# ScalarE's row fetches: three early ones in layer one, a third chunk of each tile in layer two

### Which function is being tuned?

```python
def gnn0(x, edge_index, W, b):          # row = src, col = dst, plus self loops
    norm = deg_inv_sqrt[row] * deg_inv_sqrt[col]
    xl = x @ W + b
    return segment_sum(norm[:, None] * xl[col], row, num_segments=N)

def gnn1(x, edge_index, ...):           # attention, softmax over the edges of each dst
    h = x @ W
    e = leaky_relu((h @ att_src)[src] + (h @ att_dst)[dst], 0.2)
    e = exp(e - segment_max(e, dst)[dst])
    alpha = e / (segment_sum(e, dst)[dst] + 1e-16)
    return segment_sum(h[src] * alpha[:, None], dst, num_segments=N) + bias

x = layernorm(x + gnn0(x, ...))
x = layernorm(x + gnn1(x, ...))
```

### What was edited?

In layer one ACT's part of the first three chunks that are fetched row by row (31, 63, 95) comes ahead of its copies for the second sort; SyncE's order stays. In layer two ACT fetches the third chunk of tiles 1 to 24 row by row, each after it has scaled the chunks of the tile before and cast the indices of the tile after; GpSimd leaves that chunk out, and `soften` waits for it too, since `SIDE` is now 3.

```diff
...
 
             return IBASE[k - 1] + U0 * CUTS[k - 1][PARTS] if k > 1 else 0
 
-        def order_of(others):
-
-            items = [(max(consumed(c - RING0) if c >= RING0 else 0, sorted_at(k)) + 24, 1, n)
+        def order_of(others, early):
+
+            items = [(max(consumed(c - RING0) if c >= RING0 else 0, sorted_at(k)) + (24 if n >= early else -1), 1, n)
                      for n, (k, c) in enumerate(ASIDE)]
             return [(kind, what) for key, kind, what in sorted(items + others)]
 
...
                     loads = [(IBASE[k - 2] + U0 * CUTS[k - 2][1] if k >= 2 else 0, 0, k) for k in range(1, len(PIECES))]
                     sp.wait_ge(s_yout[0], 16 * cdiv(STEPS, 2))
                     sp.wait_ge(s_yout[1], 16 * (STEPS // 2))
-                    for rows, n in order_of(loads):
+                    for rows, n in order_of(loads, 0):
                         if rows:
                             fetch_aside(n)
                         else:
...
                     turns = [(IBASE[k - 1] + U0 * CUTS[k - 1][SPREAD + n] if k >= 2 else 0, 0, (k, n))
                              for k in range(1, len(PIECES)) for n in range(TURNS)]
                     waited = False
-                    for rows, n in order_of(turns):
+                    for rows, n in order_of(turns, 3):
                         if rows:
                             if not waited:
                                 act.wait_ge(s_yout[0], 16 * cdiv(STEPS, 2))
...
 
             return ROWS[t]
 
-        SIDE = 2
+        SIDE, BY_SP = 3, 2
 
         def by_pool(c):
 
...
 
         s_bias = sem("s_bias")
         s_sidx = sem("s_sidx")
+        s_aidx1 = sem("s_aidx1")
         s_side = sems("s_side_", 2 * SIDE)
         s_col = sem("s_col")
         s_xin = sems("s_xin_", LANES)
...
             taken = [0, 0]
             bias_bc = src_f
             side_idx = upto[:, :].bitcast(I32)
+            side_idx2 = side_idx[96:97, :]
 
             def room(words):
 
...
                     def beside(t, k):
                         c = START[t] + k
                         sp.dma_start(side_idx[0:1, :], src[c * P:(c + 1) * P].rearrange("(o l) -> o l", o=1)).then_inc(s_sidx, 16)
-                        sp.wait_ge(s_sidx, 16 * ((t - 1) * SIDE + k + 1))
+                        sp.wait_ge(s_sidx, 16 * ((t - 1) * BY_SP + k + 1))
                         for r in range(0, P, U1):
                             nodes = nc.values_load_multi_w_load_instructions(
                                 side_idx[0:1, r:r + U1], engines=[mybir.EngineType.SP], min_val=0, max_val=N - 1,
...
                         if 1 <= t < TILES - 1:
                             sources(t + 1)
                         if 1 <= t < TILES:
-                            sp.wait_ge(s_mm, max(1, START[t] + SIDE - 1 - RING + NB))
-                            for k in range(SIDE):
+                            sp.wait_ge(s_mm, max(1, START[t] + BY_SP - 1 - RING + NB))
+                            for k in range(BY_SP):
                                 beside(t, k)
                     sp.wait_ge(s_srct, TILES)
                     sp.dma_start(bias_bc[:, :], bias.rearrange("(o f) -> o f", o=1).broadcast_to([P, D])
...
                         n = rows_of(t)
                         act.wait_ge(s_srct, t + 1)
                         nc.scalar.copy(gidx[:, t % 2, 0:n], ps_p[:, 1, 0:n]).then_inc(s_idx1, 1)
+
+                    def beside(t):
+                        c = START[t] + BY_SP
+                        act.dma_start(side_idx2[0:1, :], src[c * P:(c + 1) * P].rearrange("(o l) -> o l", o=1)
+                                      ).then_inc(s_aidx1, 16)
+                        act.wait_ge(s_aidx1, 16 * t)
+                        act.wait_ge(s_mm, max(1, c - RING + NB))
+                        for r in range(0, P, U1):
+                            nodes = nc.values_load_multi_w_load_instructions(
+                                side_idx2[0:1, r:r + U1], engines=[mybir.EngineType.Activation], min_val=0, max_val=N - 1,
+                                skip_runtime_bounds_check_because="they are numbers of nodes")[1]
+                            for u in range(U1):
+                                act.dma_start(ring[r + u:r + u + 1, SLOT[t] + BY_SP, :], hx[bass.ds(nodes[u], 1), :]
+                                              ).then_inc(s_side[2 * BY_SP + t % 2], 16)
 
                     for t in range(2):
                         convert(t)
...
                         if t + 2 < TILES:
                             convert(t + 2)
                             indices(t + 2)
+                        if t + 1 < TILES:
+                            beside(t + 1)
 
                     def weigh(s):
                         act.wait_ge(s_raw, s + 1)
```

### What does the profiler show before the change?

The page is one execution under the profiler, slowest core; times in us unless marked ns, Lnnn a source line. Parts: engine busy times, 40 slices in busy tenths (PEclk is TensorE's granted clock), DMA queues, the critical chain, the costliest instruction groups (busy, mean ns, idle before and its releaser), DMA issues.

```text
span 8289.9 us, 168885 instructions
## 1 busy us (share of the span) xinstructions
PE 4792.9 (58%) x16160; PEld 3611.1 (44%) x16161; DVE 5189.0 (63%) x19010; ACT 1206.3 (15%) x3996; POOL 6119.8 (74%) x6415
## 2 busy tenths in 40 slices
PE   3374766765665666676615645645645654654655
PEld 3253554444444444454504434534434433443444
DVE  7668787687587587564625645645545655654668
ACT  2000000000000000000403113113213212212324
POOL 6757777777777777777677777777777777777774
PEclk6565655555655555565755555555555555555555
DMA  4212222222222222222422222222222222222232
GB/s 139 57 44 57 56 57 55 56 57 55 56 56 55 56 54 55 55 55 55 114 48 56 56 57 56 56 57 56 56 57 56 56 57 56 56 57 56 56 71 71
DMA packets 377960, 496.23 MB, mean 60 GB/s; under 512 B 145213, under 2 KB 275774, under 8 KB 376858
## 3 DMA queue, kind: packets, MB, share of 16 engines
q0 software_dynamic: 201696, 410.15, 21.3%
q1 hardware_dynamic: 142328, 68.72, 3.2%
q10 hardware_dynamic: 33090, 9.64, 0.5%
HBM read 456.75 MB, written 31.19 MB: 59 GB/s over the span
## 4 chain that ended last, share of the span: by engine, by line
issue 19%; PE 9%; ACT 8%; DVE 5%; POOL 3%; DVEq 3%; DMA 2%; SPq 1%; POOLq 0%; ACTq 0%
PE ps_a L1867 8%; ACT ring L1739 7%; POOL ring L1680 3%; DMA ring<-hx,gidx 2%; DVE oh L2120 2%; DVEq L2132 1%; DVE acc L2127 1%; SPq L1617 1%; DVEq L2127 1%; SPq L1613 0%; PE ps_r L1788 0%; DVEq L2158 0%; PE ps_s L1792 0%; DVE rv L2091 0%; DVE pm L2076 0%
## 5 line engine op out<-in xcount | busy, mean ns | idle before, releaser
L613 POOL DMA_INDIRECT ring<-yt,gidx x3028 | 2896.8, 957 | 981.1 <-issue 503.4
L1680 POOL DMA_INDIRECT ring<-hx,gidx x3077 | 2912.4, 946 | 941.5 <-issue 727.0
L1284 PE MATMUL ps_bank<-ring,oh 128*128 x7980 | 2309.8, 437 | 1068.6 <-DVE y L1015 472.4
L1284 PEld LDWEIGHTS ps_bank<-ring,oh 128*128 128x128 f32 x7980 | 1755.4, 287 | 1621.0 <-issue 1568.3
L1867 PE MATMUL ps_a<-ring,oh 128*128 x6444 | 1991.9, 488 | 360.9 <-DVE oh L2120 226.0
L1867 PEld LDWEIGHTS ps_a<-ring,oh 128*128 128x128 f32 x6444 | 1586.2, 307 | 766.7 <-issue 592.7
L1015 DVE TENSOR_TENSOR y<-y,ps_bank 128x128 f32 x3990 | 1146.3, 287 | 766.1 <-PE ps_bank L1284 674.6
L1008 DVE TENSOR_SCALAR oh<-iota_row,dloc 128x128 f32<-128x128 f32 x3990 | 1232.9, 311 | 253.5 <-PE ps_bank L1284 157.0
L2127 DVE SCALAR_TENSOR_TENSOR acc<-acc,fade,ps_a 128x130 f32 x3152 | 1102.9, 350 | 152.0 <-PE ps_a L1867 18.1
L2120 DVE TENSOR_SCALAR oh<-iota_row,dloc 128x128 f32<-128x128 f32 x3222 | 996.7, 309 | 272.9 <-PE ps_a L1867 207.4
L1739 ACT ACTIVATE ring<-ring,wcol 128x129 f32<-128x129 f32 x3125 | 918.3, 390 | 0.8
(11 more groups left out here) (287 smaller groups left out, 2188.9 us busy)
## 6 DMA issues: line engine op xcount, KB each, us to landing
ring<-yt SPq DMA_DIRECT2D x6208, 0.5 KB
ring<-yt ACTq DMA_DIRECT2D x6208, 0.5 KB
ring<-hx SPq DMA_DIRECT2D x6144, 0.5 KB
ring<-hx,gidx POOLq DMA_INDIRECT x3077
ring<-yt,gidx POOLq DMA_INDIRECT x3028
hx<-ring SPq DMA_DIRECT2D x25, 260.0 KB, 3.8
ring<-hx SPq DMA_DIRECT2D x25, 260.0 KB, 3.2
yt<-y SPq DMA_DIRECT2D x25, 256.0 KB, 2.4
```

What stands on the lines that cost most here:

```text
L613: pool.indirect_dma_start(ring[:, c % RING0, :], None, yt, bass.IndirectOffsetOnAxis(gidx[:, k % 2, at:at + 1], 0)).then_inc(s_get[c % LAN ...
L1284: pe.matmul(ps_a[u % BUF0][:, :], oh[:, u % BUF0, :], ring[:, bass.ds(slot, 1), :].rearrange("p o f -> p (o f)"), start=True, stop=True).t ...
L1680: pool.indirect_dma_start(ring[:, (c + OFF) % RING, :], None, hx, bass.IndirectOffsetOnAxis(gidx[:, t % 2, r:r + 1], 0)).then_inc(s_gath[n ...
```

### How long did it take before?

| what | value |
|---|---|
| time, median of 3 runs | 8289.37 us (8288.1 to 8294.38) |
| profiled execution: its own time, its span | 8291.65 us, 8289.9 us |
| GpSimd busy | 6119.8 us (74%) |
| VectorE busy | 5189.0 us (63%) |
| TensorE matmul busy | 4792.9 us (58%) |
| ACT busy (issues of DMA not counted) | 1206.3 us (15%) |
| first and last gather of layer one | start at 166.4 and 4029.2 us |
| first and last gather of layer two | start at 4197.7 and 8047.1 us |
| ACT idle before its first copy of the second sort (starts 266.53 us) | 103.26 us |

### What was predicted before the run?

GpSimd's gathers bound layer two before; after the change, a loop of window, cast, row fetch and softmax, about 166.8 us a tile. Terms: 8289 + 197 + 29 + 3 - 42 = 8476 us, range 8440 to 8540.

### What happened to the run time?

Slower: a run takes 1.8% more time than it did.

The changed kernel takes 8441.71 us (median of 4 runs, 8440.15 to 8443.97) against 8289.2 us: the ratio is 1.0183, 95% interval 1.0171 to 1.0195. The forecast was slower, 8476 us in 8440 to 8540; the time lies near the low end of that.

A forecast was written before the change was run, and what follows sets the result against it.

The forecast's parts named there:

- Gathers of GpSimd bind layer two before the change: Layer two, kernel before: GpSimd's 126 back-to-back gathers of 1.25 us each set a full tile's 157.5 us.
- ACT's rows land 9.4 us later than the old start of the softmax: Layer two: ACT's fetches behind the index cast make a loop of about 166.8 us, adding 197 us over some 21 full tiles.
- The prediction's own landing time: Layer two: ACT's rows are there at about 4824, where the softmax had begun at 4814.85.
- The tile of 112 chunks takes the loop too: Layer two, tile of 112 rows: 137.5 us of gathers give way to the loop, 29 us more.
- The last tile adds 3 us: Layer two, last tile: the change adds perhaps 3 us.
- What GpSimd saves by 24 gathers fewer is lost: Layer two: taking 24 gathers from GpSimd, worth 30 us if nothing else bound, gains nothing because GpSimd only waits.
- Layer one's early fetches give 42 us: Layer one: fetches in ACT's idle 103 us remove nearly all of GpSimd's 43.63 us stall, minus 42 us, never taken back.
- The rival, by which the change would have been faster: Layer two: ACT's rows go out in under 50 us, before the last gather; 8216 us; chance of faster 0.05.

### Why the prediction came out near the low end of its range

The measured outcome is 8441.71 us against 8289.2 us, slower by 152.5 us. The main cause: ACT's 128 row fetches for the next tile stood in its program behind the cast of indices that waits for the end of TensorE's window. Window, cast, fetches and softmax became a loop of 165.7 us a tile where GpSimd's gathers had set 157.6 us. With the fetches moved ahead of the cast, and nothing else altered, a tile took 156.4 us and the kernel 8228.99 us, 61 us less than before the change. The Trainium skill, DMA: Bandwidth & Descriptors, section "Anatomy of one DMA — SWDGE (gpsimd) path", says of DMAs in general that any semaphore wait happens on the issuing sequencer before dispatch. The trace agrees: the row fetches started 2.96 us behind the cast that ACT had waited for. It was not the ring that held them, for with the fetches moved ahead of the cast the first row went out about 46 us after a softmax had started.

The steps, as the prediction put them:

- Gathers of GpSimd bind layer two before the change, 126 of 1.25 us, 157.5 us a tile. Right: 157.56 us in the trace of before.
- ACT's rows land 9.4 us later than the old start of the softmax, in each of 21 full tiles, 197 us in all. The mechanism was right and the size was off, and this is the term that missed: 8.15 us a tile, 171.2 us in all. From the start of the cast on the prediction had 0.27 for the cast, 3.1 for the list of indices, 60 for the rows and 2 for the landing, 65.4 us, and the changed kernel's trace 2.86 + 59.77 + 1.87 = 64.5 us in the mean of 22 tiles. The list of indices is requested as the cast begins, not behind it, and the last row lands a little faster; the 2 us had no row of the trace behind them. The prediction's own landing time gives 9.2 us (4824.0 - 4814.85) and not the 9.4 that it used. The term is too large by 1.2 us a tile, 26 us in 21 tiles, most of the 34 us between forecast and result.
- The tile of 112 chunks takes the loop too, 29 us. Right: 28.1 us, 165.5 instead of 137.4.
- The last tile adds 3 us. Wrong, by little: it added nothing (-0.7 us).
- What GpSimd saves by 24 gathers fewer is lost, as it only waits. Right: GpSimd's longest wait for TensorE in layer two went from 0.3 to 12.1 us, and a tile shows 9.62 us of it in one piece.
- Layer one's early fetches give 42 us and nothing takes it back. Right: the kernel with layer one's part alone took 8251.08 us, 39.3 us less than before, and GpSimd's stall of 43.6 us went; with layer two's part alone a stall of 41.0 us was back and the kernel took 8480.16 us.
- Left out of the sum: 1.4 us at the first period, and 5.8 us behind the last softmax (231.5 instead of 237.3 us). The second lies between the start of the last softmax and the first matmul of its window, 22.9 us before and 16.5 us after. In the kernel before, a block of 17 additions on GpSimd (19.2 us) starts 0.7 us behind the start of that softmax, and VectorE's operation `gap<-qf,rv` takes 1.17 us beside them; in the changed kernel the block starts 9.9 us ahead of it, and the same operation, coming behind them, takes 0.28 us. Of the six kernels traced, the three in which ACT's fetches close the loop have 15.8 to 16.5 us for this stretch and 0.28 us for the operation, the other three 22.3 to 22.9 us and 1.17 us. That the additions slow VectorE is read from these traces; no run moved them alone.
- The rival, by which the change would have been faster, asked for 128 rows in under 50 us. They took 59.74 us. That they need not be faster, only earlier, was not in the prediction: the same 60 us of fetches did not lengthen the tile once they stood ahead of the cast.

Two runs speak against the number of small transfers as the cause. All 128 fetches in the other place left the tile at GpSimd's own 156.4 us (125 gathers). And with 112 of the rows fetched singly and the other 16 by one plain transfer of other rows, the period fell by 5.11 us, to 160.6, where ACT's issues got shorter by 5.4 us in the mean: nearly one for one, as a step of a loop does. Extra time in proportion to the number of transfers would have left 164.7 us.

The Trainium skill, Perfetto Trace Analysis, section DMA Optimizations, says that balancing DMAs over the engines that can issue them may help where descriptor generation binds. Here GpSimd's issuing of gathers bound a tile of layer two, and moving one gather of 126 to ACT took 1.2 us off the tile with the fetches ahead of the cast and added 8.15 us with the same fetches behind it.

### What carries over to other kernels?

Work handed to an idle engine inherits that engine's program order. Before moving it, look for the wait that stands ahead of it in the same stream, and add its end, the whole duration and the landing: if that is later than the moment the consumer used to start, each round of the loop pays the difference, and the engine relieved only waits. Placing the same work ahead of that wait can turn a loss of 1.8% into a gain of 0.8%, as it did here. Of that gain of 61 us, 39 come from layer one; with layer one's part in both, ACT's fetches in layer two cost 191 us behind the wait (8441.71 against 8251.08 us) and gained 22 us ahead of it (8228.99). And an idle gap of 103 us takes three fetches of 33 us, if they end before the next event that the gap was waiting for.

### What did the runs show of the hardware?

- GpSimd's gathers of layer two took 947 ns each with 128 more row fetches per tile on ACT's queue beside SyncE's 256, and 946 ns without, and SyncE's 128 rows took 62.3 us in both kernels (mean of the full tiles): with three engines issuing, neither of these got slower where it can be seen.
- A row fetch cost ACT 0.467 us of issue in layer two (59.74/128) and SyncE 0.487 us (62.27/128), and the same ACT issues took 0.484 us each where only 112 were made (54.21/112). The cost of one is thus not constant to better than 4%; why stays open.
- From ACT's last issue to the start of the matmul that waited for it passed 1.63 us in the tile shown, 1.87 us in the mean of 22 tiles (1.63 to 2.22).
- An operation of VectorE on 85x128 elements took 1.17 us while GpSimd made additions of 128x512, and 0.28 us when GpSimd had ended them; so in three kernels each.
